# ScalarE reads one expert number behind each tile's activations, in place of two or four at once at places of a table

## The diff under test

The table of ScalarE keeps one `load`, at step 0, which now reads the numbers of the first two tiles. The others are read in the loop over the tiles: behind the activations of a tile stands the read of the number of the tile two further on. Before, ScalarE read 2, 4, 4, 4, 2, 2, 4 and 4 numbers at eight places of the table. There are 26 reads on either side.

```diff
-    (1, 2): {"moved.7": (20, 4), "inverse.0": (-8, 2), "tokens.0": (-7, 1), "load.0": (0, 0), "load.1": (0, 0),
-             "inverse.1": (0, 2), "tokens.1": (1, 3), "moved.0": (0, 2), "exp.1": (2, 4), "moved.1": (1, 4),
-             "load.2": (3, 3), "moved.2": (5, 4), "load.3": (12, 1), "moved.3": (11, 1), "load.4": (11, 0),
-             "moved.4": (12, 4), "exp.0": (-6, 0), "load.5": (16, 0), "moved.5": (17, 2), "load.6": (18, 4),
-             "moved.6": (17, 4), "load.7": (16, 3)},
+    (1, 2): {"moved.7": (20, 4), "inverse.0": (-8, 2), "tokens.0": (-7, 1), "load.0": (0, 0), "inverse.1": (0, 2),
+             "tokens.1": (1, 3), "moved.0": (0, 2), "exp.1": (2, 4), "moved.1": (1, 4), "moved.2": (5, 4),
+             "moved.3": (11, 1), "moved.4": (12, 4), "exp.0": (-6, 0), "moved.5": (17, 2), "moved.6": (17, 4)},
...
+LOADED_AHEAD = 2
...
-            def load(k):
-                g, t0, n = LOAD_TILES[k]
-                act.wait_ge(place_step[g], EXPERT_STEP)
-                for t in range(t0, t0 + n):
-                    picked[g, t] = nc.scalar.value_load(expert[g][:, t:t + 1], min_val=0, max_val=E - 1)
+            def load_expert(g, t):
+                if t == 0:
+                    act.wait_ge(place_step[g], EXPERT_STEP)
+                picked[g, t] = nc.scalar.value_load(expert[g][:, t:t + 1], min_val=0, max_val=E - 1)
...
                     elif step == "load":
-                        load(n)
+                        for t in range(LOADED_AHEAD):
+                            load_expert(0, t)
...
             for g in range(TILE_START + TILES):
                 if tile_at(g):
                     hidden(*tile_at(g))
+                    if tile_at(g + LOADED_AHEAD):
+                        load_expert(*tile_at(g + LOADED_AHEAD))
                 for place in range(PLACES):
                     chain_steps(*tail_step(g), place)
```

## The program it belongs to

```python
h = tokens(x)                                    # 7x7 convolution, stride 3: (16, 720, 128)
h = h + attention_0(layernorm(h))                # rotary embedding, 8 heads
z = layernorm(h)
a = layernorm(z + attention_1(z))                # with ln1_g, ln1_b
probs = softmax(a @ gate_W + gate_b)             # 8 experts
idx, gw = argmax(probs), max(probs)
hid = gelu(einsum('nd,edf->enf', a, W1) + b1)    # 128 -> 512
out_all = einsum('enf,efd->end', hid, W2) + b2   # 512 -> 128
h = h + out_all[idx of each token] * gw
```

## Where the time went without the edit

| | |
|---|---|
| median of 3 runs | 474.26 us (474.22 to 478.49) |
| the profiled execution's own time | 479.48 us |
| its span | 477.7 us (cores from 461.6 to 477.7) |
| TensorE (PE) busy | 429.8 us, 90% |
| VectorE (DVE) busy | 327.0 us, 68% |
| ScalarE (ACT) busy | 292.6 us, 61% |
| GpSimd (POOL) busy | 132.8 us, 28% |

### One profiled run, no edit

How to read it: one execution, slowest core, us unless ns; L and a number is a source line. 1 busy time by engine, 2 the same in 40 slices (tenths; PEclk the granted TensorE clock), 3 DMA queues, 4 the chain that set the end, 5 groups by cost and what they waited for, 6 DMA issues and landing times.

```text
span 477.7 us, 9552 instructions; the slowest of 8 cores (461.6 to 477.7 us)
## 1 busy us (share of the span) xinstructions
PE 429.8 (90%) x2898; PEld 288.5 (60%) x2898; DVE 327.0 (68%) x713; ACT 292.6 (61%) x698; POOL 132.8 (28%) x252
## 2 busy tenths in 40 slices
PE   6999999999899989999999999999999806878794
PEld 3999889985444545555455455555553403878793
DVE  1799986997888985786888858878961412444342
ACT  3345333216558867898878699777889721445462
POOL 2000322016334221343221532122121340244354
PEclk9999999999999998999999999999999965699998
DMA  8970702333003333003342013379100126061110
GB/s 209 307 251 3 238 1 45 68 71 68 0 1 64 67 61 132 0 2 71 72 98 83 2 27 71 71 135 215 33 1 1 29 86 148 21 141 29 27 33 26
DMA packets 22995, 35.92 MB, mean 75 GB/s; under 512 B 6107, under 2 KB 17276, under 8 KB 22882
## 3 DMA queue, kind: packets, MB, share of 16 engines
q1 hardware_dynamic: 21538, 32.23, 27.3%
q0 software_dynamic: 1408, 3.09, 2.3%
HBM read 23.36 MB, written 6.30 MB: 62 GB/s over the span
## 4 chain that ended last, share of the span: by engine, by line
PE 55%; SPq 13%; DVE 9%; ACT 7%; issue 6%; DMA 3%; another core or an unknown queue 2%; POOL 2%; ACTq 1%; DVEq 1%; POOLq 0%
PE ring L763 34%; SPq L687 12%; PE CV L763 10%; PE O L763 10%; DVE rm L1394 3%; ACT P L1146 3%; DMA big<-w_conv 2%; DMA stack_second<-parts 1%; PE CV L944 1%; DVE qk L1377 1%; DVE sq L1371 1%; ACT P L1178 1%; DVE x_parts L1298 1%; ACTq L1224 1%
## 5 line engine op out<-in xcount | busy, mean ns | idle before, releaser
L1394 DVE TENSOR_REDUCE rm<-ring 120x1 f32<-120x360 f32 x384 | 181.6, 525 | 32.0 <-PE ring L763 30.1
L1146 ACT ACTIVATE P<-ring 120x360 f32<-120x360 f32 x384 | 154.3, 474 | 36.5 <-PE ring L763 32.1
L763 PE MATMUL ring<-big 96*120 96x360 bf16 (+1 forms) x384 | 98.5, 328 | 1.8 <-ACT big L1138 0.5
L763 PE MATMUL ring<-stack_second 96*120 96x360 bf16 (+1 forms) x384 | 96.6, 330 | 3.7 <-DMA stack_second<-parts 2.1
L763 PEld LDWEIGHTS ring<-stack_second 96*120 96x120 bf16 (+1 forms) x384 | 47.2, 132 | 49.5 <-issue 26.0
L763 PEld LDWEIGHTS ring<-big 96*120 96x120 bf16 (+1 forms) x384 | 48.0, 132 | 36.6 <-issue 19.3
L1670 POOL CAST rmp<-rm 120x6 bf16<-120x6 f32 x96 | 20.1, 209 | 121.7 <-DVE rm L1403 96.7
L1178 ACT ACTIVATE P<-ring,b 128x120 f32<-128x120 f32 x104 | 28.9, 364 | 24.5 <-PE ring L763 17.7
L763 PE MATMUL O<-P,v_second 120*32 120x360 f32 x384 | 39.0, 478 | 4.0 <-issue 3.2
L763 PE MATMUL O<-P,v_first 120*32 120x360 f32 x384 | 39.0, 478 | 0.0
L763 PE MATMUL ring<-x_parts,wch 128*128 128x360 f32 x196 | 38.3, 344 | 0.0
(11 more groups left out here) (158 smaller groups left out, 583.5 us busy)
## 6 DMA issues: line engine op xcount, KB each, us to landing
raw<-x SPq DMA_DIRECT2D x12, 570.0 KB, 6.2
big<-parts SPq DMA_DIRECT2D x96, 45.0 KB, 2.1
stack_second<-parts SPq DMA_DIRECT2D x96, 45.0 KB, 2.1
w<-c_w SPq DMA_DIRECT2D x16, 256.0 KB, 5.8
big<-w_conv SPq DMA_DIRECT2D x6, 448.0 KB, 9.8
tile_rows<-sorted_rows SPq DMA_DIRECT2D x5, 483.8 KB, 8.3
sorted_rows<-c_empty SPq DMA_DIRECT2D x1, 1935.0 KB, 19.6
sorted_rows<-c_empty SPq DMA_DIRECT2D x1, 1209.4 KB, 22.3
```

What stands on the lines that cost most here:

```text
L763: return nc.tensor.matmul(out_ap, lhsT, rhs, start=start, stop=stop, skip_group_check=True, **kw)
L1146: nc.scalar.activation(P[n % NP][:, j % 2, :], half(use)[0:KB, :], ACT.Exp, scale=SCALE).then_inc(read[slot(use)], 1)
L1394: nc.vector.tensor_reduce(rm[u % 2][:, n // 2, n % 2:n % 2 + 1], half(use)[0:KB, :], AX.X, ALU.max).then_inc(read[slot(use)], 1)
```

## Timing with the edit

Run time went down by 0.59%.

| | before | changed |
|---|---|---|
| median of 16 runs each | 476.75 us | 473.68 us |
| ratio, with 95% interval | | 0.9941 (0.9918 to 0.9964) |
| the profiled execution's own time, its span | 479.48, 477.7 us | 473.99, 472.2 us |
| TensorE busy | 429.8 us | 430.6 us |
| ScalarE busy | 292.6 us | 292.8 us |

What follows compares the result with a forecast made beforehand. The prediction took TensorE to bound the last stage, the experts' 26 tiles. From 474.26 us it took 1.67 us of ended idle time and added some 0.2 us for back-to-back tiles: 472.8 us, range 471.0 to 474.8.

Steps and rivals of the forecast that it cites:

- TensorE sets the pace, and ScalarE matters only where it is late: Last stage, 26 tiles through the experts: TensorE busy 16.48 of 17.50 us; ScalarE has most of a tile's period to answer.
- Its two products for a tile, put at 1.83 us: Last stretch, some nine tiles: TensorE's two products estimated at 1.83 us a tile, against ScalarE's 1.57 us with a read.
- The wait of 0.87 us one tile later: TensorE's 0.87 us before 450.95 us was to stay, its activations standing behind a move of sorted tokens.
- The six reads cost TensorE 1.67 us: Behind the tile starting at 442.58 us: six reads in a row leave TensorE idle 1.67 us, which the change wins.
- A read is about 0.45 us: ScalarE's 2.68 us idle before activations at 446.38 us, divided by six reads: about 0.45 us a read, an estimate.
- Some +0.2 us where tiles follow back to back: Only tiles back to back, as the pair from 437.19 us, could show the added single reads: some +0.2 us.
- Four reads in a row before the 17th tile win nothing: Four reads before 451.95 us cost ScalarE 1.15 us, but TensorE's product at 453.22 follows without idle time: nothing won.
- The strongest way to the other side: Reads wait for activations, next tile's register work for reads: 0.2 us on each of some 20 tiles, giving 476.6 us.

## Afterwards

### Why the prediction was right

The prediction said 472.8 us for 474.26 before, a gain of 1.5 us, and the likeliest case to be within 1%. Measured was a ratio of 0.9941 (0.9918 to 0.9964), a median of 473.68 us, and 0.9955 (0.992 to 0.999) when it was run again. The way and the mechanism were right, the size was too small: 2.8 us were measured (1.7 to 3.9), and 2.0 us of them stand in the traces. That the time fell into the range, 471.0 to 474.8 us, is weak support, since no change at all would have done so too, and the median before, 474.26 us from 3 runs, became 476.75 us from 16.

The main cause: before, ScalarE read six expert numbers in a row behind the activations of the 14th tile, which held the next tile's activations until 3.80 us after the last ones and let TensorE idle for 1.67 us; now they follow at 1.76 us. This is the same on all eight cores, and it is shown from both sides. With nothing but four of the six reads spread over later tiles, the kernel before gained nearly all of it: 1.8 us less in the last tiles, against 2.0 us for the whole change. Its ratio of 0.9965 (0.9926 to 1.0003) agrees but would not show it alone. With six in a row put back into the changed kernel the 3.8 us came back and the ratio to the kernel before was 1.0022 (0.9992 to 1.0051).

- "TensorE sets the pace, and ScalarE matters only where it is late": right. In a stretch of 14.20 us after the change TensorE is busy for all of it, with a read behind nearly every tile. Its two products for a tile, put at 1.83 us, come every 1.76 us. The wait of 0.87 us one tile later stayed, as was said.
- "The six reads cost TensorE 1.67 us": the right place, too small. From a first product ahead of the wait to a second product behind it the starts show 1.92 us less: 453.22 - 444.92 = 8.30 us before, 448.71 - 442.33 = 6.38 us after. The idle time that the profile prints is less than what is lost, since back-to-back blocks of products, 1.05 us each, start 0.89 us apart and so overlap by 0.16 us; and the block that starts after the idle time takes 1.13 us. Over all of the last tiles it is 2.0 us.
- "A read is about 0.45 us": too low. The idle time of 2.68 us was divided by six, but the first read ran while activations were still being worked off. The chain of waits shows one each 0.54 us, and so does the kernel with twelve in place of six: (7.02 - 3.80) / 6 = 0.54 us.
- "Some +0.2 us where tiles follow back to back": this did not come. The activations of the 11th and 12th tile run back to back in 2.12 us, with a read between them after the change (434.61) as without one before (437.19). Reading each number twice changed nothing either: tiles 1.76 us apart, ratio 0.9962 (0.9924 to 0.9999). The four activations are issued about 0.12 us apart and start about 0.25 us apart, so the queue is through with them before ScalarE is. Behind the 14th tile the read starts at 440.3 us, the tile's activations run until 441.1, and the next tile's start at 441.76, when TensorE's product is there: some 1.4 us for a read of 0.54, or two.
- "Four reads in a row before the 17th tile win nothing": nearly right. With the six taken apart and these left, the last tiles took 0.2 us longer than in the changed kernel. It holds for that place only. Four of the six reads, put in a row behind the 18th tile with a copy of 0.57 us behind them, let TensorE idle 0.65 us and made the last eight tiles 1.0 us longer; that kernel's ratio was 0.9995 (0.9966 to 1.0024).
- The strongest way to the other side, 0.2 us on each of some 20 tiles, needed a read that waits for the activations and shows behind each tile. A read starts at 445.2 us, when the first of the activations ahead of it has just started (445.18), and TensorE idles behind none of the single reads from the 17th tile on, until the last tile, where it waited as long before.

Corrected terms give -2.0 us and no surcharge, 472.3 us. The measured 2.8 us (1.7 to 3.9) are consistent with that, and so is the second measurement, 2.1 us (0.5 to 3.8). Whether the rest, 0.8 us, is scatter stays open. From the last tile's activations to the end both kernels take 8.9 to 9.0 us on every core. From the first tile's activations to the 14th's they take 27.4 to 32.2 us before and 28.0 to 32.6 us after, by the core, so some tenths of a microsecond won or lost there can't be seen.

The Trainium skill, Advanced Engine Details and Errata, Sequencer Loop, says that an engine's instructions are pushed into a queue, that control instructions run in the sequencer's own code, and that other engine instructions can be read and queued meanwhile. The trace agrees in that the read at 445.2 us runs while activations queued ahead of it are still being worked off. It does not show that activations behind reads are queued meanwhile: before the change the next tile's first activation had its register work at 446.28 us, only behind the last of the six reads.

### What to carry to other kernels

Short work of an engine's queue, such as reading a value into a register, was hidden here as long as it was shorter than the work already issued plus the time until the engine's next input (one or two reads, 0.54 or 1.08 us, within some 1.4 us); six in a row, 3.2 us, were not. So spread reads, one or two behind each step; a row of four cost 0.2 us in one place and 1.0 us in another. And look for rows in which the engine's idle time is put down to issue and the bounding engine's next idle time to that engine. What such a wait costs is better read from the distance between starts, before and where no wait is, than from the printed idle time.

### What the runs showed of the hardware

- A read of an int32 from SBUF into a register of ScalarE is a load of 277 ns (median of 26, shortest 273, longest 477), register work of 147 ns and a check of 18 ns, 0.54 us from one to the next. For the load alone the Trainium skill, DMA: Bandwidth & Descriptors, Latency and other measured facts, has a floor of about 600 ns; with 277 ns the trace of the kernel before does not agree, and the measurement decides.
- An idle time of TensorE can cost more than itself. With six reads in a row TensorE was idle for 1.67 us, and the granted clock was 1.00 in the stretches around it (443.20 to 452.50 us). With twelve it was idle for 4.91 us, and the clock was 0.53 in the 4 us from 449.00 on. Six more reads cost 4.6 us in the last tiles, where the reads alone make 3.2.
